# Attention units reordered, stack loads moved to another queue, weight work and norm steps redistributed in an eight-core transformer block

**Profile.** The page is one execution under the profiler, slowest core; times in us unless marked ns, Lnnn a source line. Parts: engine busy times, 40 slices in busy tenths (PEclk is TensorE's granted clock), DMA queues, the critical chain, the costliest instruction groups (busy, mean ns, idle before and its releaser), DMA issues.

```text
span 200.5 us, 4368 instructions; the slowest of 8 cores (197.3 to 200.5 us)
## 1 busy us (share of the span) xinstructions
PE 181.8 (91%) x1432; PEld 100.9 (50%) x1434; DVE 154.8 (77%) x305; ACT 135.3 (67%) x287; POOL 95.6 (48%) x186
## 2 busy tenths in 40 slices
PE   6599976999699999999999997798999999999993
PEld 2262211232133332333232422387999988889992
DVE  2878974899389897989899644358996996488994
ACT  2366502787468878888788684487685979676870
POOL 7368889477656776878852200001023420033530
PEclk9998886788778888888888888888888888899999
DMA  5899531225413331000000000000700000600001
GB/s 115 240 302 361 180 102 22 80 64 130 121 58 108 105 68 42 0 4 0 4 0 2 4 0 5 0 0 2 211 3 0 5 0 5 207 3 0 0 14 40
DMA packets 18078, 13.07 MB, mean 65 GB/s; under 512 B 9896, under 2 KB 14088, under 8 KB 18056
## 3 DMA queue, kind: packets, MB, share of 16 engines
q1 hardware_dynamic: 17768, 12.80, 23.5%
q10 hardware_dynamic: 288, 0.00, 0.1%
HBM read 10.72 MB, written 2.05 MB: 64 GB/s over the span
## 4 chain that ended last, share of the span: by engine, by line
PE 59%; DMA 10%; POOL 7%; issue 6%; SPq 5%; ACT 5%; DVE 5%; POOLq 1%; ACTq 0%; DVEq 0%
PE o_ps L1103 16%; PE ring L1087 7%; PE slot L1071 6%; DMA stacks<-mparts 6%; PE slot L1144 5%; PE ring L1186 4%; PE slot L1147 4%; PE slot L1146 4%; DMA picks_in<-picks 4%; PE ring L1188 4%; PE ring L1189 4%; SPq L374 3%; ACT probs L621 3%; POOL negmax L506 2%; SPq L415 1%
## 5 line engine op out<-in xcount | busy, mean ns | idle before, releaser
L621 ACT ACTIVATE probs<-ring 128x512 f32<-128x512 f32 x128 | 69.5, 597 | 31.5 <-PE ring L1087 31.4
L747 DVE TENSOR_REDUCE halfmax<-slot 128x2 f32<-128x1024 f32 x64 | 78.5, 1226 | 15.5 <-PE slot L1071 12.2
L1103 PE MATMUL o_ps<-probs,vst 128*32 128x256 f32 x512 | 47.5, 450 | 4.2 <-ACT probs L621 4.2
L923 DVE TENSOR_TENSOR hid_low<-hid,hid_high 128x256 fp32r<-128x256 f32 (+1 forms) x68 | 37.2, 568 | 10.0 <-ACT hid_high L636 9.6
L633 ACT ACTIVATE hid<-slot,given 128x256 f32<-128x256 f32 (+1 forms) x68 | 32.2, 516 | 9.3 <-PE slot L1147 8.9
L1087 PE MATMUL ring<-stacks 64*128 64x256 bf16 x256 | 28.7, 307 | 3.8 <-DMA stacks<-mparts 3.8
L1071 PE MATMUL slot<-stacks 64*128 64x512 bf16 x128 | 28.4, 440 | 1.3 <-DMA stacks<-scr 1.3
L506 POOL TENSOR_SCALAR negmax<-halfmax 128x1 f32<-128x1 f32 x64 | 17.1, 288 | 18.7 <-DVE halfmax L747 18.7
L530 POOL TENSOR_TENSOR acc<-acc,gated 128x256 f32<-128x256 f32 (+1 forms) x11 | 11.0, 1002 | 30.3 <-DVE gated L946 30.3
L1071 PEld LDWEIGHTS slot<-stacks 64*128 64x128 bf16 x128 | 6.2, 93 | 34.9 <-issue 27.6
L636 ACT CAST hid_high<-hid 128x256 fp32r<-128x256 f32 (+1 forms) x55 | 23.3, 461 | 0.0
(11 more groups left out here) (151 smaller groups left out, 235.9 us busy)
## 6 DMA issues: line engine op xcount, KB each, us to landing
w_raw<-w SPq DMA_DIRECT2D x20, 256.0 KB, 6.1
stacks<-scr SPq DMA_DIRECT2D x12, 144.0 KB
gate_in<-gates_scr SPq DMA_DIRECT2D x2, 640.0 KB, 5.5
stacks<-mparts SPq DMA_DIRECT2D x62, 0.5 KB, 2.0
picks_in<-picks SPq DMA_DIRECT2D x1, 768.0 KB, 8.8
gate_in<-gates_scr SPq DMA_DIRECT2D x2, 384.0 KB, 5.1
scr<-k_parts SPq DMA_DIRECT2D x1, 576.0 KB, 4.6
x_res<-x SPq DMA_DIRECT2D x2, 256.0 KB, 3.1
```

Of the source, the lines that this page charges most:

```text
L621: held(A(probs[:, u % PROBS_RING, 2 * d + a, :], ring[m % 3][:, :], ACT.Exp, scale=SCALE), s2_full, m + 1).then_inc(exp_done, 1)
L747: held(V.tensor_reduce(halfmax[:, u % MAX_RING, :, tile, of_keys], slots[n % SLOTS][:, :, :], AX.X, ALU.max, negate=True), s1_full, n + 1) ...
L923: ins = V.tensor_tensor(hid_low[:, n % 2, k, 0:size], hid[:, n % 2, k, 0:size], hid_high[:, n % 2, k, 0:size].bitcast(F32), ALU.subtract). ...
L1103: last = mm(o_ps[VCOLS * h:VCOLS * (h + 1), 0:QUERIES], vst[:, c, head, :], probs[:, u % PROBS_RING, c // 2 * 2 + a, at], start=(c == 0), ...
```

**Old kernel.**

| | before |
|---|---|
| median of 3 runs | 202.78 us |
| the profiled execution's own time | 202.04 us |
| its span, slowest core | 200.5 us |
| spans of the 8 cores | 197.3 to 200.5 us |
| TensorE matmul busy | 181.8 us (91%) |
| VectorE busy | 154.8 us (77%) |
| ScalarE busy | 135.3 us (67%) |
| GpSimd busy | 95.6 us (48%) |
| chain that ended last | TensorE 59%, DMA 10%, GpSimd 7%, issue 6%, SyncE's queue 5%, ScalarE 5%, VectorE 5% |

**Computes.**

```python
x = L0_attn_x                                   # [4, 1024, 128]
x = x + attn(layernorm(x), ln_g, ln_b, Wq, bq, Wk, bk, Wv, bv)
x = x + ffn(layernorm(x), ...)
# attn: xn = norm(x) * ln_g + ln_b; q, k, v = xn @ W + b, 16 heads of 8
#       y = softmax(q k^T / sqrt(8)) v
# ffn:  2 shared experts and 8 routed ones (128 -> 512 -> 128, exact gelu), each on rmsnorm(u) * g;
#       out = u + sum of shared + the 2 routed experts of highest score, weighted by
#       score / sum of scores, with scores = sigmoid(u @ centroids)
```

**Modification.** The order of the units becomes a list, so that both groups of tokens come first with the two pairs built on TensorE, and then each group with the other six pairs. ScalarE's queue loads the stacks of pairs 2, 3 and 4 before the first exponential, and SyncE's those of pairs 5, 6 and 7, one pair after each unit's rows; all rows of unit 0 go by SyncE. Four experts are fetched early, not five, six weight splits precede the first maxima, not ten, and fewer warming matmuls are issued. Quads 0, 2, 3, 4 (first group) and 1, 5 are turned in three items, quads 6 and 7 later. The reciprocal roots of the second norm are one power on GpSimd, and the first norm is interleaved with one turned item, not two.

```diff
+UNIT = [(g, p) for g in range(GROUPS) for p in range(2)] + [(g, p) for g in range(GROUPS) for p in range(2, PAIRS)]
...
-TURN_ITEMS = {STEPS * UNITS: (0, 1), STEPS * UNITS + 1: (2, 3), STEPS * UNITS + 2: (4, 5), STEPS * UNITS + 3: (6,)}
+FIRST_QUADS = [m for m in range(QUADS) if UNIT[2 * m][0] == 0]
+OTHER_QUADS = [m for m in range(QUADS) if UNIT[2 * m][0] == 1]
+TURN_ITEMS = {STEPS * UNITS: FIRST_QUADS[0:2], STEPS * UNITS + 1: FIRST_QUADS[2:4], STEPS * UNITS + 2: OTHER_QUADS[0:2]}
+LATE_QUADS = OTHER_QUADS[2:4]
...
-FETCHED_EARLY, W_BEFORE, W_EACH = 5, 10, 3
-WARM_FIRST, WARM_STACKS, WARM_MAXIMA, WARM_STEP = 16, 2, 3, 2
+FETCHED_EARLY, W_BEFORE, W_EACH = 4, 6, 3
+LOADED_EARLY = 4
+WARM_FIRST, WARM_STACKS, WARM_MAXIMA, WARM_STEP = 16, 2, 2, 1
...
+            send_rows(sp, 0)
             sp.wait_ge(ones_set, 2)
             sp.wait_ge(q_out, 16 * PARTS)
             sp.wait_ge(k_out, 16 * PARTS)
-            load_stacks(2)
-            load_stacks(3)
-            send_rows(sp, 0, (1,))
             for u in range(1, UNITS):
                 send_rows(sp, u)
-                if u < 3:
-                    load_stacks(2 * u + 2)
-                    load_stacks(2 * u + 3)
-                elif u < 3 + EXPERTS - FETCHED_EARLY:
-                    fetch(FETCHED_EARLY + u - 3)
+                if u < PAIRS - LOADED_EARLY:
+                    load_stacks(sp, LOADED_EARLY + u)
+                elif u < PAIRS - LOADED_EARLY + EXPERTS - FETCHED_EARLY:
+                    fetch(FETCHED_EARLY + u - PAIRS + LOADED_EARLY)
...
+            def take_roots(g):
+                pool.wait_ge(ln2_step, NORM_STEPS * g + 2)
+                G.tensor_tensor(roots[:, g, 2, :], roots[:, g, 0, :], halves[:, :], ALU.pow).then_inc(roots_ready, 1)
...
-            send_rows(act, 0, (0,))
+            act.wait_ge(ones_set, 2)
+            act.wait_ge(q_out, 16 * PARTS)
+            act.wait_ge(k_out, 16 * PARTS)
+            for p in range(BUILT, LOADED_EARLY + 1):
+                load_stacks(act, p)
...
             for part in range(NORM_PARTS - 1):
                 norms2(0, part)
-                if part == 4:
+                if part == 3:
                     turned_item(turned[2])
-                elif part == 8:
-                    turned_item(turned[3])
...
             dve.wait_ge(t_full, 1)
-            normalise(QUADS - 1, misc)
+            for i, m in enumerate(LATE_QUADS):
+                normalise(m, misc[:, i * QUERIES:(i + 1) * QUERIES])
```

More of the change, by code:

```diff
@@ L73, in weighed @@
     return min(CAUGHT_UP - WEIGH_FROM + 2 * (s - CAUGHT_UP), TILES * QUADS - 2)
-TURN_ITEMS = {STEPS * UNITS: (0, 1), STEPS * UNITS + 1: (2, 3), STEPS * UNITS + 2: (4, 5), STEPS * UNITS + 3: (6,)}
-ROWS_ITEM, ROUTE_ITEM = STEPS * UNITS + 4, STEPS * UNITS + 5
-TURNED_AT = {LAST_STEP - LEAD + 1: STEPS * UNITS, LAST_STEP - LEAD + 2: STEPS * UNITS + 1,
-             LAST_STEP - LEAD + 3: STEPS * UNITS + 2, LAST_STEP - 2: STEPS * UNITS + 3}
+FIRST_QUADS = [m for m in range(QUADS) if UNIT[2 * m][0] == 0]
+OTHER_QUADS = [m for m in range(QUADS) if UNIT[2 * m][0] == 1]
+TURN_ITEMS = {STEPS * UNITS: FIRST_QUADS[0:2], STEPS * UNITS + 1: FIRST_QUADS[2:4], STEPS * UNITS + 2: OTHER_QUADS[0:2]}
+LATE_QUADS = OTHER_QUADS[2:4]
+ROWS_ITEM, ROUTE_ITEM = STEPS * UNITS + 3, STEPS * UNITS + 4
+TURNED_AT = {LAST_STEP - LEAD + 1 + i: STEPS * UNITS + i for i in range(len(TURN_ITEMS))}
+QUAD_ORDER = [m for quads in TURN_ITEMS.values() for m in quads] + LATE_QUADS
+NORMALISED = sum(len(quads) - 1 for quads in TURN_ITEMS.values()) + len(LATE_QUADS)
 COPY_O_BEHIND = 2 * STEPS + STEPS
@@ L127 @@
 EASED_CHUNK = 1
-TURN_AT, SCORE_AT, GATES_AT = 4, 5, (1, 9)
+ROOTS_AT, TURN_AT, SCORE_AT, GATES_AT = 1, 4, 5, (1, 9)
 GATE_PARTS = (slice(0, EARLY - E_SHARED), slice(EARLY - E_SHARED, E_ROUTED))
@@ L138 @@
 TANH_PARTS = 3 + SQUARINGS
[L139 to L144, removed]
+NORM_PARTS, GATE_STEPS = 10, 8 + TANH_PARTS
+LOW_FROM, LOW_STEPS = 1, 3
 COLUMNS, at = {}, 0
@@ L191, in transformer_block @@
         zeros = sb("zeros", [P, 8], F32)
+        halves = sb("halves", [P, 2 * GTILES], F32)
         loaded = sb("loaded", [P, 2], F32)
@@ L328, in transformer_block @@
         ln2_step = sem("ln2_step")
+        halves_set = sem("halves_set")
+        roots_ready = sem("roots_ready")
         r_ready = sem("r_ready")
@@ L359, in transformer_block, with send_rows @@
         block = ctx.enter_context(nc.Block())
-        NORM_STEPS = 5 + 3 * ROUNDS
+        NORM_STEPS = NORM_PARTS - 4
         W_STEPS = 5
         ROUTED = [n for n, (e, _, _) in enumerate(FFN[:DIRECT]) if e >= E_SHARED]
-        def send_rows(eng, u, heads=(0, 1)):
-            g, p = divmod(u, PAIRS)
+        def send_rows(eng, u):
+            g, p = UNIT[u]
             for part in range(MAX_PARTS):
                 eng.wait_ge(split_done, MAX_PARTS * u + part + 1)
-                for a in heads:
+                for a in range(2):
                     row = SIDE * a + part
@@ L375, in send_rows, with load_stacks @@
                                   ).then_inc(rows_in[u % MAX_RING], 16)
+        def load_stacks(eng, p):
+            for a, row in enumerate(STACK_AT):
+                head = (2 * p + a) * DH
+                eng.dma_start(stacks[row:row + STACK, p, :], scr[:, head:head + DH, :]).then_inc(stack_in[p - BUILT], 16)
         @block.sync
@@ L457, in _ @@
             G.memset(zeros[:], 0.0).then_inc(zeros_set, 1)
+            G.memset(halves[:], -0.5).then_inc(halves_set, 1)
             G.memset(acc[:, :], 0.0).then_inc(acc_cleared, 1)
@@ L522, in _ @@
                 split_w(n)
+            def take_roots(g):
+                pool.wait_ge(ln2_step, NORM_STEPS * g + 2)
+                G.tensor_tensor(roots[:, g, 2, :], roots[:, g, 0, :], halves[:, :], ALU.pow).then_inc(roots_ready, 1)
+            pool.wait_ge(halves_set, 1)
+            take_roots(0)
             def add_up(n):
@@ L537, in _ @@
                                     1.0, 1.0, ALU.mult, ALU.mult).then_inc(high_eased, 1)
+                if n == ROOTS_AT:
+                    take_roots(1)
                 if n - LAG in ROUTED:
@@ L750, in normalise @@
             def normalise(m, place, ends=None):
-                g, j = divmod(m, QUADS // GROUPS)
-                o = place[:, 0:QUERIES].rearrange("p (t h c) -> p t h c", t=GTILES, h=HEADS)
+                g, p = UNIT[2 * m]
+                o = place.rearrange("p (t h c) -> p t h c", t=GTILES, h=HEADS)
                 V.reciprocal(rsum[:, m, :, :].unsqueeze(3), o[:, :, :, DH:DH + 1]).then_inc(rsum_done, 1)
-                y = y_all[:, g * GTILES:(g + 1) * GTILES, HEADS * DH * j:HEADS * DH * (j + 1)].rearrange("p t (h d) -> p t h d", h=HEADS)
+                y = y_all[:, g * GTILES:(g + 1) * GTILES, 2 * DH * p:2 * DH * (p + 2)].rearrange("p t (h d) -> p t h d", h=HEADS)
                 held(V.tensor_tensor(y, o[:, :, :, 0:DH], rsum[:, m, :, :].unsqueeze(3).to_broadcast([P, GTILES, HEADS, DH]), ALU.mult),
-                     rsum_done, m + 1).then_inc(norm_done if ends is None else ends, 1)
+                     rsum_done, QUAD_ORDER.index(m) + 1).then_inc(norm_done if ends is None else ends, 1)
             def turned_item(k):
@@ L762, in turned_item @@
                 for i, m in enumerate(quads):
-                    normalise(m, slots[k % SLOTS][:, i, :], slot_read if m == quads[-1] else None)
+                    normalise(m, slots[k % SLOTS][:, i, 0:QUERIES], slot_read if m == quads[-1] else None)
             def norms2(g, part):
@@ L776, in norms2 @@
                     else:
-                        dve.wait_ge(norm_done, QUADS // 2)
+                        dve.wait_ge(norm_done, NORMALISED)
                     V.tensor_tensor(x_res[:, ts, :], x_res[:, ts, :], y_all[:, ts, :], ALU.add).then_inc(x1_done, 1)
@@ L804, in norms2 @@
                 elif part == 4:
-                    last = V.tensor_scalar(r(1).bitcast(I32), r(0).bitcast(I32), 1, None, ALU.logical_shift_right)
-                elif part == 5:
-                    last = V.tensor_scalar(r(2).bitcast(I32), r(1).bitcast(I32), -1.0, MAGIC, ALU.mult, ALU.add)
+                    dve.wait_ge(roots_ready, g + 1)
+                    last = V.tensor_tensor(r(3), r(2), r(2), ALU.mult)
                 elif part < NORM_PARTS - 3:
-                    if part % 3 == 0:
-                        last = V.tensor_tensor(r(3), r(2), r(2), ALU.mult)
-                    elif part % 3 == 1:
+                    if part == 5:
                         last = V.scalar_tensor_tensor(r(4), r(3), -0.5, r(0), ALU.mult, ALU.mult)
@@ L1100, in weigh @@
                     u, a = 2 * m + h // 2, h % 2
-                    head = 2 * (u % PAIRS) + a
+                    head = 2 * UNIT[u][1] + a
                     at = slice(c % 2 * QUERIES, (c % 2 + 1) * QUERIES)
@@ L1117, in turned_item @@
                 quads = TURN_ITEMS[k]
-                pe.wait_ge(o_copied, quads[-1] + 1)
+                pe.wait_ge(o_copied, max(quads) + 1)
```

(4 more changed lines are left out.)

**Outcome.** New time over old: 1.0198, so slower.

The changed kernel took 206.58 us (206.54 to 206.74, 4 runs) against 202.69 us for the kernel before on the same chip: ratio 1.0198, 95% interval 1.0167 to 1.0229. It is 3.9 us slower, where 1.9 us faster was forecast.

A forecast was written before the change was run, and what follows sets the result against it. Attention was taken as 64 steps bounded by TensorE at about 1.3 us each, starting and possibly stalling on the rows of maxima. Gains 2.3 + 1.8 - 2.2 = 1.9 us from 202.8 gave 200.9 us, range 198.0 to 203.4.

The forecast's parts named there:

- What bounds the start: First rows of maxima at attention's start: six early splits let them leave 2.9 us earlier; 2.3 us gained.
- The wait ahead of unit 3: TensorE's wait for unit 3's rows: two loads precede them, not four, and no scores wait for a load; 1.8 us gained.
- The new wait on expert 4: GpSimd stands 4 us at expert 4's first split and splits unit 5's maxima about 3 us late; 2.2 us lost.
- The second half gains nothing: Second half: shorter first norm, roots and one fewer turned item gain nothing; shorter second norm against one more late quad, nothing.
- The strongest way to the other side: Expert 4's fetch lands as slowly as 6 us and first rows gain only 1 us: about 204 us; slower overall 0.22.

**Why the prediction was wrong.**

**What bounds the start: right. Its size: wrong, and in sign.** The prediction took 2.3 us as gain at the start, with the words that "six stack loads run beside them, so I leave the landing near its 4.00 us". This is the step that failed. GpSimd did begin its first maxima 2.3 us sooner, but the last row of the first unit landed after 7.47 us, and the first shifted scores began 2.4 us later than before (34.7 against 32.3 us): an error of 4.7 us in one term, more than the 3.9 us that the change costs and enough to turn the sum around. The landing of 4.00 us was itself measured behind four stack loads, and the prediction carried it over to six that are issued beside the rows. The loads in the timeline before, then in that of after (start us, us, queue, line, what):

```profile
24.15 3.14 SPq L415 DMA_DIRECT2D stacks<-scr  x4
...
23.43 1.33 ACTq L389 DMA_DIRECT2D stacks<-scr  x1
...
24.79 3.63 ACTq L389 DMA_DIRECT2D stacks<-scr  x5
```

A smaller part of the same term was the issuing. GpSimd began its maxima 2.8 us sooner as the median, near the 2.9 us that the prediction worked out, but four issues in one queue took 1.3 to 1.5 us more than two in each of two queues, not the 0.6 us that were left for them. With the loads moved behind the rows the start was therefore 1.8 us sooner than before, not 2.3 us (30.5 against 32.3 us). The rates of the DMA in the kernel after, from 23 to 36 us in 40 slices, would have been the thing to estimate:

```profile
DMA  0000005213304324444445334235353513003133
GB/s 0 0 0 0 0 0 76 57 57 161 113 28 57 48 85 143 142 133 114 133 114 164 114 104 76 95 114 143 114 168 95 75 48 21 28 19 38 57 142 142
...
q10 hardware_dynamic: 324, 0.88, 21.6%
q1 hardware_dynamic: 1194, 0.13, 7.8%
```

`q10` is ScalarE's queue: 0.88 MB, issued from 23.4 to 28.4 us, at some 110 GB/s, so under way until about 33 us, although the 16 engines are on the mean less than half busy. The rows, of 0.5 KB each, were issued from 25.9 to 28.0 us and were all in at 35.5 us. A row is not one packet: `q1`, SyncE's queue, moved 1194 packets of 0.13 MB in all in this window, in which it sent eight rows, so by an estimate well over 100 packets a row. Whether it is the bytes or the number of packets that held the rows was not tried. With the loads moved behind the rows, the last row landed in 3.17 us, and with one pair of loads left beside them in 2.97 us.

The Trainium skill, "Trainium Kernel Development and Optimization", section Key Constraints, says that DMAs of SyncE's, ScalarE's and GpSimd's queues run on the same 16 engines and interleave, and that issuing from several saves only the issue time. The traces agree: another queue did not keep the loads out of the rows' way (7.47 us), and what the move saved was SyncE's issue time, 0.7 us a load.

**The wait ahead of unit 3: right in direction, and in size partly by luck.** Forecast were 1.8 us, read from a wait of 1.92 us on the slowest core; on the other cores this wait had been 0 to 1.1 us. With two loads ahead of those rows in place of four, six of eight cores do not wait there any more. The stretch from the first shifted scores to unit 3 became 1.3 us shorter as the median, more than the wait alone had cost most cores; what gave the rest was not separated.

**The new wait on expert 4: right in mechanism, too small in price.** Forecast were 4 us of standing for GpSimd, a split of unit 5's maxima about 3 us late, and 2.2 us lost; GpSimd stood 4.19 us, the split was 2.6 to 3.3 us late, and TensorE waited 2.0 to 3.0 us. The prediction's own terms for the fetch (four row issues, two fetch issues, a landing of 3.4 us) add up to 7.0 us, not 6.5; the landing took 3.10 us. What the 2.2 us left out is the clock: it was granted at 0.50 for 3 to 7 us behind the wait. The stretch from unit 3 to unit 6 became 3.7 us longer than before, and with expert 4 fetched early 3.0 us of that went. That edit alone brought the ratio from 1.0198 to 1.0087.

**"The second half gains nothing": it lost 0.8 us.** The first norm, earlier and shorter, gained nothing, as said: VectorE then idled 7.8 to 8.5 us where it had idled 2.44 us before the turned rows. The second norm's power took GpSimd 1.06 us, in place of eight small operations on VectorE. From the turned rows to the end the kernel took 0.8 us more. The clock explains little of it: it fell to 0.50 for 3.4 us in this stretch on five cores, but before the change on four. Among the cores where it did not, the stretch took 73.4 to 73.6 us, against 72.5 to 73.0 before; among those where it did, 74.0 to 74.5 against 73.6 to 73.7. So some 0.5 to 0.7 us is work or waiting that the change added. That may be too little: the clock rose from 0.81 to 1.00 at 175 to 178 us in both kernels, when the changed one had more left to do, and so it did more of it at the higher clock. In the kernel with both causes mended, where the stretch began at 122.0 us and not at 129.0, it took 74.8 us. Whether the second late quad or the power costs this was not tried.

**The main cause of the measured 3.9 us**: the stacks of three pairs loaded at once by ScalarE's queue beside the first rows (moving them behind the rows took the ratio to the kernel before from 1.0198 to 1.0036), and second the fetch of expert 4, one unit too late (to 1.0087 alone). The first edit gives back more than the 2.4 us by which the start was late, because the earlier split of the maxima then counts: its shifted scores begin 4.2 us sooner, at 30.5 us and not 34.7. With both mended the kernel took 200.67 us (4 runs, to 201.77), where the kernel before took 201.93 us on that chip (200.87 to 203.34). The strongest way to the other side that the prediction named, a start that gains only 1 us amid the loads and a slow fetch of 6 us, had the right place for the first half, but not the size: the start came 2.4 us later than before. The fetch landed in 3.10 us. By the prediction's own terms that way comes to 204.8 us, not 204.

**What to carry to other kernels.**

A latency of a small transfer read from a trace holds only for the traffic around it: ask how many bytes the change puts under way ahead of it, divide by the rate that the trace shows, and compare that with when it must land. Another queue did not keep the loads out of the way here. When an in-order helper engine serves both a critical chain and background work, line up each background operation's data with the unit in which it is met: one figure (four experts fetched early, not five) put 4.2 us in front of the critical maxima. And moving work off an engine that had been waiting anyway (2.44 us here) only lengthens its wait.

**What the runs showed of the hardware.**

- Beside six loads of 144 KB a row write of 0.5 KB landed in 7.47 us (6.3 to 7.6 us on eight cores) with the DMA engines less than half busy on the mean; beside two such loads it took 2.1 to 3.3 us. Here the mean busy share said little of the latency that a small transfer saw.
- After a stretch in which TensorE was busy 0.40 of 2.00 us, the granted clock was 0.50 for the next 6 us, with TensorE busy 1.98 and 2.00 of every 2.00 us from the second window on. So a wait of 2.0 to 3.0 us came with a stretch that was 3.7 us longer.
- On every core that stood at 0.81, in the profiles of all seven kernels, the granted clock rose to 1.00 at 174 to 178 us of the span, although the kernels were up to 7 us apart in their work by then. So a microsecond saved ahead of that moment moves work from 1.00 to 0.81, and where TensorE sets the pace it is worth some 0.8 us, by an estimate from these two clocks.
- One power operation on GpSimd, with two float32 operands of 128x4, took 1.06 us; its 128x1 operations on the maxima take 0.29 us each.
